# Second attention of a two-layer gated cross-attention block: two key tiles per step, three banks for maxima, key splitting on GpSimd

### Which function is being tuned?

```python
def cross_attention(query, context, mask, Wq, bq, Wkv, bkv, Wout, bout, num_heads):
    b, sq, d = query.shape            # 16, 56, 128
    skv = context.shape[1]            # 1500
    hd = d // num_heads               # 8
    scale = hd ** (-0.5)
    q = query @ Wq + bq
    kv = context @ Wkv + bkv
    kv = kv.reshape(b, skv, 2, num_heads, hd).transpose(2, 0, 3, 1, 4)
    k, v = (kv[0], kv[1])
    q = q.reshape(b, sq, num_heads, hd).transpose(0, 2, 1, 3)
    scores = jnp.einsum('bhid,bhjd->bhij', q, k) * scale
    scores = jnp.where(mask[:, None, None, :], -jnp.inf, scores)
    attn = jax.nn.softmax(scores, axis=-1)
    out = jnp.einsum('bhij,bhjd->bhid', attn, v)
    out = out.transpose(0, 2, 1, 3).reshape(b, sq, d)
    return out @ Wout + bout
```

### What does the change do?

The loop goes in six steps of two key tiles. A step issues on TensorE: a maximum, the scores of two tiles, a maximum, the values of two tiles, a maximum, one projection chunk, a maximum. Maxima use three banks throughout (`PS[0]` to `PS[2]`), and 12 instead of 8 maxima of sample 1 come ahead of the loop. Projections go to half of a score bank, in each of the six steps, and all of them are kept by ScalarE; a fourth `p1` buffer is added. The keys' remainder is no longer computed by VectorE: ScalarE keeps the projected keys in float32 (`kf`), and GpSimd writes both the rounded copy and the remainder from it (`split_keys`). Two chunks of keys of sample 2 are projected ahead of the loop, so two of the three chunks run one sample further ahead. The maxima's rows are loaded (`load_max`) after the second chunk of stacked keys instead of after the first. The diff is cut; lines of `...` stand for what is left out.

```diff
@@ -74,6 +74,9 @@
 PAIRS = H // 2
 PQ = 2 * SQ
 KC = 3
+STEPS = KT // 2
+EARLY = SLOTS * 2 * KC + 2
+FIRST_MAX = 12
 VH = DH1 + 1
 VW = 160
...
@@ -202,7 +206,8 @@
         kstack = [sb(f"kstack{s}", [P, HG, SKP], F32R, scope=two) for s in range(SLOTS)]
         k12 = sb("k12", [P, 2, SKP], F32R, scope=two)
         V = [sb(f"V{s}", [P, KT, VW], scope=two) for s in range(SLOTS)]
-        p1 = [sb(f"p1_{s}", [P, 2, 2 * QCOLS], scope=two) for s in range(3)]
+        p1 = [sb(f"p1_{s}", [P, 2, 2 * QCOLS], scope=two) for s in range(4)]
+        kf = [sb(f"kf{c}", [P, 512], scope=two) for c in range(KC)]
         mx3 = sb("mx3", [PQ, PAIRS, KC], scope=two)
         negm = sb("negm", [P, 32], scope=two)
         negmT = sb("negmT", [P, 32], scope=two)
...
@@ -312,7 +319,7 @@
         k12_rows = nc.dram_tensor("k12_rows", (B, P, 2, SKP), F32).ap()
-        MB, MB3 = (PS[1], PS[2]), (PS[1], PS[2], PS[0])
+        MB = (PS[1], PS[2], PS[0])
...
@@ -401,7 +409,7 @@
                     sp.wait_ge(v_done, (b + 2) * KC)
                     sp.dma_start(ctxT[1 - s][:, :], a["ctxT"][bass.ds(b + 3, 1)].rearrange("o p n -> (o p) n")).then_inc(ctxT_loaded[1 - s], 16)
                 for c in range(KC):
-                    if c == 1 and not (last and s == 1):
+                    if c == KC - 1 and not (last and s == 1):
                         load_max(b + 1, 1 - s)
                     if not last:
                         sp.wait_ge(st_done, b * KT + 4 * (c + 1))
...
@@ -470,7 +478,6 @@
             def store_keys(b, c):
                 cols = slice(c * 512, (c + 1) * 512)
-                pool.wait_ge(k2_kept, b * KC + c + 1)
                 pool.dma_start(k12_rows[bass.ds(b, 1), :, :, cols].rearrange("o p k n -> (o p) k n"),
                                raw(k12[:, :, cols])).then_inc(k12_stored[c], 16)
...
+            for n in range(SLOTS * KC + 2):
+                pool.wait_ge(k2_kept, n + 1)
+                store_keys(n // KC, n % KC)
+            nc.gpsimd.memset(zero[:, :], 0.0).then_inc(zero_done, 1)
+            pool.wait_ge(zero_done, 1)
+            def split_keys(b, c, n):
+                cols = slice(c * 512, (c + 1) * 512)
+                pool.wait_ge(k1_kept, b * KC + c + 1)
+                pool.wait_ge(k12_stored[c], b * 16)
+                nc.gpsimd.tensor_tensor(k12[:, 0, cols], kf[c][:, :], zero[:, :].to_broadcast([P, 512]), ALU.add).then_inc(kr1_done, 1)
+                pool.wait_ge(kr1_done, n)
+                nc.gpsimd.tensor_tensor(k12[:, 1, cols], kf[c][:, :], k12[:, 0, cols].bitcast(F32), ALU.subtract).then_inc(kr2_done, 1)
+                pool.wait_ge(kr2_done, n)
+                store_keys(b, c)
...
+            def body1(i, s, more):
+                b = i * SLOTS + s
+                split_keys(b + SLOTS, 2, b * KC + 1)
+                expand(qm[s], b + SLOTS, qm_done)
+                if more:
+                    split_keys(b + SLOTS + 1, 0, b * KC + 2)
+                expand(qs[1 - s], b + 1, qs_done)
+                if more:
+                    split_keys(b + SLOTS + 1, 1, b * KC + 3)
...
+            def keys(s, c, psum):
+                pe.matmul(psum, wk1[:, :], ctxT[s][:, c * 512:(c + 1) * 512], start=True, stop=True).then_inc(k_done, 1)
+            def values(s, c, psum):
                 for t in range(4):
                     mm = pe.matmul(psum[:, t * P:(t + 1) * P], ctxT[s][:, (4 * c + t) * P:(4 * c + t + 1) * P], wv1[:, :], start=True, stop=True)
                 mm.then_inc(v_done, 1)
...
+                psum = MB[m % 3]
                 if first is None:
-                    psum = MB[m % 2]
-                    pe.wait_ge(m1_kept, b * NM + (m - 1))
-                else:
-                    psum = MB3[first % 3]
-                    if first >= 3:
-                        pe.wait_ge(m1_kept, first - 2)
+                    pe.wait_ge(m1_kept, b * NM + (m - 2))
+                elif first >= 3:
+                    pe.wait_ge(m1_kept, first - 2)
...
-            def scores1(s, t):
+            def scores1(s, t, slot):
                 for g in range(HG):
-                    mm = pe.matmul(wide[t % 2][:, g // 2, (g % 2) * QCOLS:(g % 2 + 1) * QCOLS],
+                    mm = pe.matmul(wide[slot][:, g // 2, (g % 2) * QCOLS:(g % 2 + 1) * QCOLS],
                                    kstack[s][:, g, t * P:(t + 1) * P], qs[s][:, g, :, :], start=True, stop=True)
                 mm.then_inc(st_done, 1)
             def values1(s, t):
-                p = p1[t % 3][:, :, :].rearrange("p a c -> p (a c)")
+                p = p1[t % 4][:, :, :].rearrange("p a c -> p (a c)")
                 for g, (head, cnt, row, col) in enumerate(PGROUPS):
                     mm = pe.matmul(PVB[row:row + 32, col:col + cnt * SQ], V[s][:, t, VH * head:VH * head + 32],
                                    p[:, head * SQ:(head + cnt) * SQ],
...
-            for m in range(PAIRS):
+            for m in range(FIRST_MAX):
...
-            scores1(0, 0)
-            scores1(0, 1)
-
...
+            scores1(0, 0, 1)
+            scores1(0, 1, 0)
+            def body1(i, s, more, last):
+                b = i * SLOTS + s
+                final = last and s == 1
+                def next_maxima(u, ks):
+                    for k in ks:
+                        if u < 3 and not final:
+                            maximum(b + 1, 1 - s, i + s, FIRST_MAX + 4 * u + k)
+                        if u >= 3 and not last:
+                            maximum(b + SLOTS, s, i + 1, 4 * (u - 3) + k)
+                def next_scores(t, slot):
+                    if t < KT:
+                        scores1(s, t, slot)
+                    elif not final:
+                        if t == KT:
                             pe.wait_ge(c_loaded[1 - s], 64 * (i + s + 1))
                             pe.wait_ge(qs_done, b + 2)
-                            scores1(1 - s, 0)
-                        if final and t == 1:
-                            pe.wait_ge(rden_done, 1)
-                            pick_rows(0, 0, PS[0]).then_inc(heads_done, 1)
-
-            with pe.Fori(0, B // SLOTS - 1) as i:
-                body1(i, False)
-            body1(B // SLOTS - 1, True)
+                        scores1(1 - s, t - KT, slot)
+                for u in range(STEPS):
+                    t0, slot = 2 * u, u % 2
+                    next_maxima(u, (0,))
+                    pe.wait_ge(exp1_done, b * KT + t0 + 2)
+                    next_scores(t0 + 2, slot)
+                    if u == 0:
+                        pe.wait_ge(v_kept, (b + (1 if final else 2)) * KC)
+                    elif not last:
+                        if u == 1:
+                            pe.wait_ge(k1_kept, (b + 3) * KC)
+                        elif u in (2, 4):
+                            pe.wait_ge(v_kept, (b + 2) * KC + u // 2)
+                        elif more:
+                            pe.wait_ge(k1_kept, (b + 3) * KC + u // 2)
+                    next_scores(t0 + 3, 1 - slot)
+                    next_maxima(u, (1,))
+                    if u == 0:
+                        pe.wait_ge(pv_bank_free, b + 1)
+                    values1(s, t0)
+                    values1(s, t0 + 1)
+                    next_maxima(u, (2,))
+                    if not last:
+                        pe.wait_ge(exp1_done, b * KT + t0 + 3)
+                        psum = wide[slot][:, 0, :]
+                        if u == 0:
+                            keys(s, 2, psum)
+                        elif u % 2 == 1:
+                            values(s, u // 2, psum)
+                        elif more:
+                            if u == 2:
+                                pe.wait_ge(ctxT_loaded[1 - s], 16 * (B // SLOTS + 2 + s) + 16 * i)
+                            keys(1 - s, u // 2 - 1, psum)
+                    next_maxima(u, (3,))
+                    if last and s == 0 and u == 4:
+                        pe.wait_ge(m1_kept, B * NM)
+                        pick_rows(1, 0, PS[0]).then_inc(sums_done, 1)
+                    if final and u == 0:
+                        pe.wait_ge(rden_done, 1)
+                        pick_rows(0, 0, PS[0]).then_inc(heads_done, 1)
...
-            def body1(i, last):
+            def exp1(n, t, slot):
+                act.wait_ge(st_done, n)
+                nc.scalar.activation(p1[t % 4][:, :, :], wide[slot][:, :, 0:2 * QCOLS], ACT.Exp, scale=SCALE1).then_inc(exp1_done, 1)
+            def keep_keys(b, c, psum):
+                act.wait_ge(k_done, b * KC + c + 1)
+                act.wait_ge(k12_stored[c], b * 16)
+                nc.scalar.activation(kf[c][:, :], psum, ACT.Identity, bias=bcol[:, 0:1]).then_inc(k1_kept, 1)
+            def body1(i, s, more, last):
+                b = i * SLOTS + s
+                final = last and s == 1
+                for u in range(STEPS):
+                    slot = u % 2
+                    for k in range(2):
+                        t = 2 * u + 2 + k
```

(109 more changed lines are left out.)

### Where does the old version spend its time?

One profiled execution on the slowest core, in us unless ns is written; L12 is line 12 of the kernel. 1 busy time (PEld: TensorE's weight loads), 2 busy tenths in 40 slices (PEclk: granted clock), 3 DMA queues, 4 the chain that ended last, 5 costly groups with the idle time before them and its releaser, 6 DMA issues.

```text
span 814.3 us, 16740 instructions
## 1 busy us (share of the span) xinstructions
PE 743.4 (91%) x6193; PEld 523.6 (64%) x6193; DVE 490.2 (60%) x1002; ACT 347.1 (43%) x508; POOL 147.4 (18%) x128
## 2 busy tenths in 40 slices
PE   5889999796999689999999999999999999998895
PEld 5548988796666336666666666676667667554442
DVE  1445655104355695767777776777767777514776
ACT  2324454301145404455555555545546545441343
POOL 3032321003111012022211221122102221000032
PEclk9999999688599767999999999999999999996798
DMA  9516877200057103665757576747575755200000
GB/s 227 193 66 212 277 255 260 83 1 1 0 164 214 52 0 109 166 188 163 189 168 185 161 203 170 184 157 204 155 207 150 200 124 150 81 1 0 1 1 23
DMA packets 39830, 108.79 MB, mean 134 GB/s; under 512 B 6461, under 2 KB 8042, under 8 KB 39546
## 3 DMA queue, kind: packets, MB, share of 16 engines
q1 hardware_dynamic: 32890, 83.25, 37.6%
q0 software_dynamic: 6912, 25.17, 8.2%
HBM read 82.62 MB, written 25.72 MB: 133 GB/s over the span
## 4 chain that ended last, share of the span: by engine, by line
PE 67%; DMA 13%; DVE 9%; SPq 7%; issue 2%; ACT 1%
PE bank L744 11%; PE bank L764 10%; DMA kstack<-k_rows 8%; PE wide L757 7%; PE wide L589 6%; PE bank L675 4%; SPq L384 4%; PE bank L630 3%; PE bank L564 3%; DMA ctxn<-in_ctxn 3%; DVE mx L1258 3%; PE wide L861 3%; PE bank L575 2%; PE bank L751 2%; PE wide L665 2%
## 5 line engine op out<-in xcount | busy, mean ns | idle before, releaser
L1258 DVE TENSOR_REDUCE mx<-bank 112x1 f32<-112x512 f32 x384 | 257.4, 688 | 110.4 <-PE bank L744 110.1
L1000 ACT ACTIVATE p<-wide 128x896 f32<-128x896 f32 x192 | 174.2, 916 | 131.4 <-PE wide L757 131.4
L744 PE MATMUL bank<-kstack,qm 97*112 97x512 f32 x384 | 177.0, 471 | 15.6 <-DMA kstack<-k_rows 12.9
L757 PE MATMUL wide<-qs,kstack 128*128 128x224 f32 x768 | 135.6, 303 | 0.2 <-ACT p L1000 0.2
L757 PEld LDWEIGHTS wide<-qs,kstack 128*128 128x128 f32 x768 | 111.8, 194 | 28.9 <-issue 23.8
L764 PE MATMUL bank<-p,V 128*32 128x168 f32 (+1 forms) x2304 | 129.3, 300 | 0.0
L764 PEld LDWEIGHTS bank<-p,V 128*32 128x32 f32 x2304 | 75.5, 109 | 53.0 <-issue 42.2
L744 PEld LDWEIGHTS bank<-kstack,qm 97*112 97x112 f32 x384 | 69.7, 182 | 59.5 <-DVE mx L1258 30.0
L474 POOL DMA_DIRECT2D k_rows<-k x48 | 33.1, 689 | 355.3 <-DVE k L1215 348.5
L589 PE MATMUL wide<-p0T,ctxn 108*128 108x64 f32 x448 | 59.8, 297 | 5.2 <-DMA ctxn<-in_ctxn 4.2
L589 PEld LDWEIGHTS wide<-p0T,ctxn 108*128 108x128 f32 x448 | 57.5, 211 | 8.5 <-issue 5.5
(11 more groups left out here) (177 smaller groups left out, 815.4 us busy)
## 6 DMA issues: line engine op xcount, KB each, us to landing
kstack<-k_rows SPq DMA_DIRECT2D x144, 256.0 KB
ctxT<-in_ctxT SPq DMA_DIRECT2D x32, 768.0 KB, 7.0
k_rows<-k POOLq DMA_DIRECT2D x48, 512.0 KB, 3.1
ctxn<-in_ctxn SPq DMA_DIRECT2D x16, 756.0 KB
w<-in_w SPq DMA_DIRECT2D x3, 512.0 KB
f<-in_f SPq DMA_DIRECT2D x2, 768.0 KB
kstack<-mask_rows SPq DMA_DIRECT2D x48, 8.0 KB
qs<-negmT SPq DMA_DIRECT2D x48, 1.0 KB
```

The costliest lines, as they stand in the source:

```text
L744: pe.matmul(psum[0:PQ, :], q, kstack[s][0:MAX_ROW, pair // 2, c * 512:(c + 1) * 512], start=True, stop=True).then_inc(m1_done, 1)
L757: mm = pe.matmul(wide[t % 2][:, g // 2, (g % 2) * QCOLS:(g % 2 + 1) * QCOLS], kstack[s][:, g, t * P:(t + 1) * P], qs[s][:, g, :, :], start ...
L1000: nc.scalar.activation(p1[t % 3][:, :, :], wide[t % 2][:, :, 0:2 * QCOLS], ACT.Exp, scale=SCALE1).then_inc(exp1_done, 1)
L1258: nc.vector.tensor_reduce(mx3[:, pair, c:c + 1], psum[0:PQ, :], AX, ALU.max).then_inc(m1_kept, 1)
```

### What were the times without the change?

| what | value |
|---|---|
| time, median of 3 runs | 818.66 us (809.34 to 821.3) |
| profiled execution: its time, its span | 815.96 us, 814.3 us |
| busy in the span: TensorE matmul, VectorE, ScalarE, GpSimd | 743.4, 490.2, 347.1, 147.4 us |
| granted TensorE clock in each 50 us from 345 to 645 us | 1.00 of full speed |
| TensorE busy in 495 to 545 us | 48.12 of 50 us |
| VectorE, one reduction of a maximum (L1258) | 688 ns, x384 |
| ScalarE, one exponential of a tile (L1000) | 916 ns, x192 |
| GpSimd, one expansion of queries, 896 columns (L494) | about 1.79 us, x32 |
| TensorE idle ahead of maxima (L744), ended by the DMA of `kstack` | 12.9 us in all |

### What was expected?

TensorE was taken to bound the second attention. A sample becomes 24.0 us: 14 save 2.7 each, 38; the last two some 2 each, extra maxima cost 3: 818.66 - 39 = 780 us, 765 to 801 in 8 of 10 cases.

### Did it help?

New time over old: 0.9555, so faster.

| | before | after |
|---|---|---|
| time, median | 818.64 us (809.34 to 821.3) | 782.06 us (773.69 to 784.37) |
| ratio, 95% interval | | 0.9555 (0.951 to 0.960) |
| span of the profiled execution | 814.3 us | 777.2 us |
| TensorE, VectorE, ScalarE, GpSimd busy | 743.4, 490.2, 347.1, 147.4 us | 715.4, 453.3, 345.1, 241.1 us |

A forecast was written before the change was run, and what follows sets the result against it.

The forecast's parts named there:

- TensorE bounds it, so what counts is how its blocks follow each other: Second attention: TensorE busy 48.12 of 50 us at clock 1.00, VectorE's reductions 16.5 us a sample, so TensorE's block order counts.
- Fewer changes of kind make a step 3.0 us instead of 3.38: TensorE's two-tile step: same matmuls with fewer changes of block kind take 3.0 us instead of 3.38, with a chunk 3.9.
- Second scores 0.37 us: In TensorE's step, the scores of the second tile, right behind those of the first, add 0.37 us.
- 1.1 us of a sample is waiting, and most of it goes: Second attention: 1.1 us a sample is waiting; three banks and removing VectorE's key and value copies take away most.
- 0.6 us for the key DMA and the score bank: Each sample: 0.6 us left for the key DMA's shrinking lead and the score bank a projection holds until ScalarE keeps it.
- The last two samples save 2 us each, more maxima ahead of the loop cost 3: Ends of the attention loop: last two samples save some 2 us each; four more maxima ahead cost 4 x 0.69, 3 us.
- The way to the other side, late queries from GpSimd: GpSimd's three splits and two expansions deliver queries late; samples ending 4 us late would give about 837 us; slower: 0.04.

### Why was the prediction right, and where its steps missed?

The time came out at 782.06 us where 780 was forecast (765 to 801). The main cause: TensorE runs the second attention almost without waits, and putting the values of two tiles together saves 1.87 us a sample, as an order with a maximum between them took 26.05 us a sample where the changed kernel takes 24.18. Of the 2.55 us that a sample lost against the kernel before (26.73), the order as a whole gives 1.33 (1.87 by the values, less 0.54 by the scores) and the other parts 1.22, of which the later load of the maxima's rows, put alone into the kernel before, gave 0.68, by a run with only the old order put back (25.51 us a sample, 798.91 us in all). The forecast had 2.2 us for the order, 1.1 for waits, and 0.6 off for the score bank and the key DMA: 2.7. Booked in the same way, 1.87 + 1.22 - 0.54 = 2.55 were measured. The size of each term was near, but the first comes from the values alone and not from all changes of kind.

- **"TensorE bounds it, so what counts is how its blocks follow each other": held.** For the changed kernel's 13 middle samples the profile lists no wait of TensorE's matmuls on a DMA or another engine, at a clock of 1.00, and four kernels that issue the same work in different orders within a step ranged from 23.62 to 26.05 us a sample.
- **"Fewer changes of kind make a step 3.0 us instead of 3.38": the size was near, the rule behind it wrong.** Every step carries a chunk, and took 4.04 us where 3.9 was forecast for that; the two scores make most of the difference (0.97 us on average in two steps, forecast 0.44 + 0.37). The rule holds for the values only. Their pair, with what follows, took 1.08 us (forecast 0.45 + 0.60), and the weight loads of values stood idle 0.25 us each time that they followed a maximum, 156 times in 13 samples with the values apart and 78 with them together. Before the change, the same kind of gap stood ahead of them 149 times, 36.7 us in all; after, 78 times, 19.3 us. A passage of the Trainium skill fits this, in "TensorEngine Tiling (Array Packing)", section Key Properties: "Mode switching requires drain". The values use blocks of 128x32 in an array that the other matmuls use as a whole or nearly so (128x128, 97x112); one more visit to them in each of six steps cost 1.87 / 6 = 0.31 us, so the trace agrees that a switch costs time. A drain itself no run here shows, and the idle time is not the same at every switch: with values right behind scores none is listed ahead of them.
- **"Second scores 0.37 us": mis-sized, and the pairing of scores gains nothing.** Two scores in a row took 0.89 us where nothing held them, twice the 0.44 of one alone; the forecast's 0.37 had no row behind it. In two neighbouring steps of the changed kernel they took 0.92 and 1.02, because the second waits until ScalarE has kept the chunk in its score bank. With a maximum between the two scores a sample took 23.62 us and the kernel 771.37 us, so the pairing of scores, with the bank that it has to wait for, cost 0.56 us a sample.
- **"1.1 us of a sample is waiting, and most of it goes": near, 1.22 us, not all of it waiting.** About 0.1 us of it is work moved ahead of the loop, as the 13 samples hold two chunks of keys fewer; over 12 samples with equal chunks it is 1.12 us. Waits of maxima for VectorE went from 19.0 to 2.4 us in 13 samples, those for the stacked keys from 11.9 to none. The later load of the maxima's rows, put alone into the kernel before, gave 0.68 us a sample (26.05 us, 810.75 us in all). The rest, some 0.4 us, goes to the parts that VectorE lost and to the new places of maxima; which of them gives how much stays open. The third bank is not needed for it: with two banks and the projections in a bank of their own a sample took 23.79 us, and the whole kernel the same 782.14 us.
- **"0.6 us for the key DMA and the score bank": right in sum, wrong in part.** The key DMA cost nothing. The score bank that a projection holds made two scores 1.02 and 0.92 us instead of 0.89, 0.16 us in two steps or 0.48 a sample. This is the same cost as that of pairing the scores, told from the other side: with the projections in a bank of their own 0.39 us a sample came back, or 0.55 over 12 samples with equal chunks.
- **"The last two samples save 2 us each, more maxima ahead of the loop cost 3": 0.6 and 2.0 saved, 2.0 lost.** The loss is no measure of the maxima: in the four other kernels with these maxima ahead of the loop, the first sample ended between 332.0 and 340.9 us (339.1 in the changed kernel, 337.1 before), at a granted clock of 0.85 to 0.66 in 300 to 331 us. With these and a sample of 24.18 us where 24.0 was forecast, the profiled saving would be 33.8 us where 39 was forecast; the part behind the attention, the same code, ran 3.3 us shorter at a higher granted clock (0.87 instead of 0.81), which makes it 37.1.
- **The way to the other side, late queries from GpSimd, did not come.** Splitting a chunk of keys on GpSimd took 1.04 + 1.28 us where 1 + 1 was reckoned; GpSimd's busy time rose from 147.4 to 241.1 us, and TensorE did not wait for it.

### What carries over to other kernels?

Before a reordering is priced by "fewer changes", price each change from the timeline by itself: here a visit to the values' narrow blocks cost 0.31 us and was worth halving, while bringing the scores together gained nothing and cost a wait. Idle time that the profile lists ahead of an instruction shows where to look, not what it costs. Pairing needs its surroundings: the same pairing of values put alone into the old loop gained nothing (819.77 us). There three maxima came one after another with only scores among them, and the waits of maxima for VectorE to empty one of two banks rose from 19.0 to 28.6 us in 13 samples. A scratch bank that is borrowed from a pipeline's own buffers is paid for at the next use of that buffer.

### What did the runs show of the hardware that was not expected?

The idle time ahead of a values block's weight loads depends on what runs ahead of it: 0.25 us behind a maximum (one matmul of 512 columns), none listed behind scores (four matmuls of 224 columns), though the scores then take 0.53 us until the values start instead of the 0.44 until a maximum. A maximum between two scores took 0.24 us until the next start (508.92 to 509.16, in the kernel with the scores apart), one ahead of the values or behind them 0.33 and 0.32 (483.32 to 483.65, 484.73 to 485.05, in the changed kernel). What makes the difference was not tried.
